# Row maxima of attention scores taken as a + relu(b - a), with key differences made by TensorE

**Profiler page.** One profiled execution on the slowest core, in us unless ns is written; L12 is line 12 of the kernel. 1 busy time (PEld: TensorE's weight loads), 2 busy tenths in 40 slices (PEclk: granted clock), 3 DMA queues, 4 the chain that ended last, 5 costly groups with the idle time before them and its releaser, 6 DMA issues. The chain is left out here.

```text
span 1522.9 us, 24394 instructions
## 1 busy us (share of the span) xinstructions
PE 1327.6 (87%) x6498; PEld 880.4 (58%) x6498; DVE 1080.8 (71%) x5685; ACT 705.4 (46%) x1531; POOL 600.7 (39%) x751
## 2 busy tenths in 40 slices
PE   6756779989998998998899899899897299999996
PEld 2434345555556646555554664554444289998996
DVE  1396998999899899889989989995552623222222
ACT  2323426745754674665566467356454022222221
POOL 5035324234333324424342432341101256666673
PEclk9977889999998999999999999989998599999999
DMA  6201432262162334317035332621711346266551
GB/s 232 72 1 35 100 61 56 71 146 44 35 150 53 71 94 115 64 48 154 31 63 118 85 66 70 138 37 62 161 29 56 133 131 211 73 227 222 198 181 30
DMA packets 91947, 149.42 MB, mean 98 GB/s; under 512 B 34579, under 2 KB 43161, under 8 KB 87737
## 3 DMA queue, kind: packets, MB, share of 16 engines
q1 hardware_dynamic: 73736, 94.97, 26.4%
q0 software_dynamic: 18096, 53.19, 10.7%
HBM read 153.94 MB, written 42.86 MB: 129 GB/s over the span
## 5 line engine op out<-in xcount | busy, mean ns | idle before, releaser
L1079 DVE TENSOR_REDUCE nmax<-fr 128x1 f32<-128x512 f32 x512 | 330.2, 680 | 56.7 <-PE fr L539 56.1
L872 ACT ACTIVATE pt<-fr 128x512 f32<-128x512 f32 x512 | 276.0, 608 | 92.4 <-PE fr L539 89.8
L539 PE MATMUL fr<-ks,qs 128*128 128x512 f32 x512 | 220.6, 485 | 28.5 <-DVE nmax L1079 13.6
L539 PE MATMUL fr<-qs,ks 128*128 128x512 f32 x512 | 205.3, 479 | 19.7 <-DVE nmax L1079 13.0
L1181 POOL TENSOR_TENSOR m<-m,e 128x1024 f32<-128x1024 f32 x32 | 75.8, 2370 | 257.2 <-DVE m L1015 204.6
L539 PEld LDWEIGHTS fr<-qs,ks 128*128 128x128 f32 x512 | 98.3, 202 | 122.2 <-issue 58.9
L539 PEld LDWEIGHTS fr<-ks,qs 128*128 128x128 f32 x512 | 94.2, 197 | 106.2 <-DVE nmax L1079 47.0
L703 PE MATMUL ob<-pt,v 128*32 128x512 f32 x1024 | 139.4, 617 | 0.5 <-ACT pt L872 0.5
L539 PE MATMUL xs<-M,xnT 128*128 128x512 f32 x256 | 126.4, 618 | 1.2 <-ACT xnT L760 1.0
L539 PE MATMUL xt<-VW,pT 128*128 128x256 f32 x512 | 122.7, 395 | 2.6 <-ACT pT L760 1.3
L539 PEld LDWEIGHTS xt<-VW,pT 128*128 128x128 f32 x512 | 99.5, 198 | 19.3 <-ACT hnT L761 4.5
(11 more groups left out here) (188 smaller groups left out, 2620.2 us busy)
## 6 DMA issues: line engine op xcount, KB each, us to landing
parts_d<-parts SPq DMA_DIRECT2D x32, 512.0 KB, 3.5
qs<-parts_d SPq DMA_DIRECT2D x128, 128.0 KB, 4.1
ks<-parts_d SPq DMA_DIRECT2D x128, 128.0 KB, 5.5
xy_d<-xy SPq DMA_DIRECT2D x32, 256.0 KB, 3.4
xyf<-xy_d SPq DMA_DIRECT2D x32, 256.0 KB, 3.2
rows_d<-row SPq DMA_DIRECT2D x32, 256.0 KB, 3.0
xb<-x SPq DMA_DIRECT2D x16, 256.0 KB, 2.8
kbd<-kT_d SPq DMA_DIRECT2D x16, 128.0 KB, 3.1
```

Source lines behind the costliest of these rows:

```text
L539: return pe.matmul(o, l, r, start=first, stop=last)
L872: act.activation(pt[:, t % 2, h, :], fr_bank(b, "st", 16 * g + n)[:, :], ACT.Exp, scale=D ** -0.5)\
L1079: v.tensor_reduce(nmax[:, g % 2, 4 * h + t:4 * h + t + 1], fr_bank(b, "fs", 16 * g + n)[:, :], AX.X, ALU.max, negate=True).then_inc(fr_sig ...
```

**Old kernel.**

- median of 3 runs: 1521.04 us (1520.98 to 1528.2)
- profiled execution, its own time: 1524.69 us
- its span: 1522.9 us
- granted TensorE clock, mean: 0.935 of full speed
- busy in the span: TensorE matmuls: 1327.6 us (87%)
- VectorE: 1080.8 us (71%)
- ScalarE: 705.4 us (46%)
- GpSimd: 600.7 us (39%)

**Reference program.**

```python
hn = _layernorm(x, ln1_g, ln1_b)
q = (hn @ wq + bq).reshape(b, s, NH, D).transpose(0, 2, 1, 3)
k = (hn @ wk + bk).reshape(b, s, NH, D).transpose(0, 2, 1, 3)
v = (hn @ wv + bv).reshape(b, s, NH, D).transpose(0, 2, 1, 3)
scores = jnp.einsum('bhqd,bhkd->bhqk', q, k) / jnp.sqrt(jnp.float32(D))
attn = jax.nn.softmax(scores, axis=-1)
o = jnp.einsum('bhqk,bhkd->bhqd', attn, v)
...
x = x + (o @ wo + bo)
# then layernorm, gate, the chosen expert of 8 (256 -> 1024 -> 256), and the residual
```

**Patch.** The 512 keys of a head are halved. TensorE forms the differences (upper half less lower half) of the projected keys once per batch, by identity and negated identity matmuls; these too are split, stored and loaded. The first pass then writes a = the scores of the lower 256 keys and b - a = the scores of the 256 key differences. ScalarE takes relu(b - a) into SBUF (three buffers), and VectorE adds a and takes the maximum over 256 columns in one instruction. Since max(a, b) = a + relu(b - a), its maximum is the row maximum; the sign is put in later, where ScalarE copies the turned maxima. The key stacks have two slots instead of three and a transfer of their own, `xt` becomes a third bank in the turns of `xs`, and `xn` has two buffers. The table `AT` and `PERIOD` have new values throughout; of them only `PERIOD` is shown.

```diff
-PERIOD = 134.36
+PERIOD = 122.51
...
-NXS, NXT, NFR = 2, 1, 4
-XS_TURN = turns("M", "VW", "sc", "pT")
-XT_TURN = turns("xt", "av", "yt")
+NXS, NFR = 3, 4
+XS_TURN = turns("M", "VW", "sc", "pT", "xt", "av", "yt")
 FR_TURN = turns("proj", "v", "fs", "ct", "st", "ot", "oT", "wo", "zT", "gt")
 PICK_TURN = turns("tk")
-STACK = 16 * 9
+STACK, KEYS = 16 * 9, 16 * 4
+NREL = 3
 NSLOT = 3
 SLOT = (0, 1, 2, 0)
-PROJ = (("q", 0), ("k", 0), ("q", 1), ("k", 1))
+PROJ = (("q", 0), ("k", 0), ("d", 0), ("q", 1), ("k", 1), ("d", 1))
...
-        ks = sa("ks", [P, 4 * NSLOT, S], F32R)
+        ks = sa("ks", [P, 8, S], F32R)
+        kd = sa("kd", [P, 8, S // 2], F32R)
+        diff = sa("diff", [P, 2, S // 2], F32R)
+        unit = sa("unit", [P, P], F32R)
+        minus = sa("minus", [P, P], F32R)
+        over = sa("over", [P, NREL, S // 2])
...
-        xs = [bank(f"xs{n}") for n in range(2)]
-        xt = bank("xt")
+        xs = [bank(f"xs{n}") for n in range(NXS)]
+        xt = xs[2]
...
             def parts_store(b):
-                for n in range(4):
+                for n, (name, mt) in enumerate(PROJ):
                     yield due(b, "ps", n)
-                    base, mt = 2 * (n % 2), n // 2
+                    which = n % 3
                     if n == 0:
                         for slot in range(NSLOT):
                             wait(sp, stack_loaded[slot], STACK * b * SLOT.count(slot))
+                        for q in keys_loaded:
+                            wait(sp, q, KEYS * 2 * b)
                     fr_read(sp, b, "proj", n)
-                    sp.dma_start(parts_d[base:base + 2, mt * P:(mt + 1) * P, :].rearrange("j p s -> p j s"),
-                                 parts[:, n % 2, :, :].bitcast(F32)).then_inc(parts_stored[n % 2], 16)
+                    if name == "d":
+                        dst, src = diff_d[:, mt * P:(mt + 1) * P, :], diff[:, :, :]
+                    else:
+                        dst, src = parts_d[2 * which:2 * which + 2, mt * P:(mt + 1) * P, :], parts[:, which, :, :]
+                    sp.dma_start(dst.rearrange("j p s -> p j s"), src.bitcast(F32)).then_inc(parts_stored[which], 16)
...
+                last = before(b, g, 2, G)
+                if last is not None:
+                    fr_written(sp, last[0], "fs", 16 * last[1] + 15)
+                for which in (0, 2):
+                    sp.wait_ge(parts_stored[which], 32 * b + 16 + 16 * (g // 2))
 
                 def rows(part):
                     return parts_d[part, 64 * g:64 * g + 64, :].rearrange("(h d) s -> d h s", d=D)
 
+                def diff_rows(part):
+                    return diff_d[part, 64 * g:64 * g + 64, :].rearrange("(h d) s -> d h s", d=D)
+
                 for r, part in enumerate((0, 0, 1, 1)):
                     sp.dma_start(qs[D * r:D * r + D, sl, :].bitcast(F32), rows(part)).then_inc(stack_loaded[slot], 16)
-                for r, part in enumerate((2, 3, 2, 3)):
-                    sp.dma_start(ks[D * r:D * r + D, sl, :].bitcast(F32), rows(part)).then_inc(stack_loaded[slot], 16)
+                for r, part in enumerate((0, 1, 0, 1)):
+                    sp.dma_start(kd[D * r:D * r + D, 4 * (g % 2):4 * (g % 2) + 4, :].bitcast(F32), diff_rows(part))\
+                      .then_inc(stack_loaded[slot], 16)
                 sp.dma_start(qs[4 * D:4 * D + 1, sl, :].bitcast(F32).rearrange("o h (t c) -> o (h t) c", c=P),
                              zrow[:, :]).then_inc(stack_loaded[slot], 16)
+
+            def keys_load(b, g):
+                yield due(b, "sk", g)
+                last = before(b, g, 2, G)
+                if last is not None:
+                    fr_written(sp, last[0], "st", 16 * last[1] + 15)
+                sp.wait_ge(parts_stored[1], 32 * b + 16 + 16 * (g // 2))
+                for r, part in enumerate((2, 3, 2, 3)):
+                    sp.dma_start(ks[D * r:D * r + D, 4 * (g % 2):4 * (g % 2) + 4, :].bitcast(F32),
+                                 parts_d[part, 64 * g:64 * g + 64, :].rearrange("(h d) s -> d h s", d=D))\
+                      .then_inc(keys_loaded[g % 2], 16)
...
             def projections(b):
                 for n, (name, mt) in enumerate(PROJ):
                     yield due(b, "proj", n)
                     if n == 0:
-                        xt_read(pe, b, "yt", NT - 1)
+                        xs_read(pe, b, "yt", NT - 1)
+                    if name == "d":
+                        fr_read(pe, b, "proj", n - 1)
+                        o = fr_slot(b, "proj", n)
+                        for j in range(4):
+                            half = slice(S // 2 * (j // 2), S // 2 * (j // 2 + 1))
+                            ins = mm(o[:, 0:S // 2], (minus if j < 2 else unit)[:, :], parts[:, 1, j % 2, half], j == 0, j == 3)
+                        ins.then_inc(fr_full, 1)
+                        continue
                     o = fr_slot(b, "proj", n)
                     for k in range(KT):
                         ins = mm(o[:, :], fw[name][:, k, mt * P:(mt + 1) * P], hnT[:, k, :], k == 0, k == KT - 1)
...
                     if n == 0:
                         pe.wait_ge(stack_loaded[slot], STACK * (b * SLOT.count(slot) + SLOT[:g + 1].count(slot)))
+                        pe.wait_ge(keys_loaded[g % 2], KEYS * (2 * b + g // 2 + 1))
                     o = fr_slot(b, "fs", 16 * g + n)
-                    mm(o[:, :], qs[:, 4 * slot + h, t * P:(t + 1) * P], ks[:, 4 * slot + h, :]).then_inc(fr_full, 1)
+                    left, key = qs[:, 4 * slot + h, t * P:(t + 1) * P], 4 * (g % 2) + h
+                    mm(o[:, 0:S // 2], left, ks[:, key, 0:S // 2])
+                    mm(o[:, S // 2:S], left, kd[:, key, :]).then_inc(fr_full, 1)
...
-                    mm(o[:, :], ks[:, sl, t * P:(t + 1) * P], qs[:, sl, :]).then_inc(fr_full, 1)
+                    mm(o[:, :], ks[:, 4 * (g % 2) + h, t * P:(t + 1) * P], qs[:, sl, :]).then_inc(fr_full, 1)
...
             def parts_high(b):
                 for n, (name, mt) in enumerate(PROJ):
                     yield due(b, "ph", n)
                     fr_written(act, b, "proj", n)
-                    wait(act, parts_stored[n % 2], 16 * (2 * b + n // 2))
-                    copy(parts[:, n % 2, 0, :], fr_bank(b, "proj", n)[:, :], 1.0, cv("b" + name, mt)).then_inc(part_hi, 1)
+                    wait(act, parts_stored[n % 3], 16 * (2 * b + n // 3))
+                    if name == "d":
+                        copy(diff[:, 0, :], fr_bank(b, "proj", n)[:, 0:S // 2]).then_inc(part_hi, 1)
+                        continue
+                    last = before(b, n, 2, 6)
+                    if name == "k" and last is not None:
+                        fr_written(act, last[0], "proj", last[1])
+                    copy(parts[:, n % 3, 0, :], fr_bank(b, "proj", n)[:, :], 1.0, cv("b" + name, mt)).then_inc(part_hi, 1)
...
+            def upper_keys(b, g):
+                for n in range(16):
+                    yield due(b, "ab", 16 * g + n)
+                    fr_written(act, b, "fs", 16 * g + n)
+                    last = before(b, 16 * g + n, NREL, 16 * G)
+                    if last is not None:
+                        fr_read(act, last[0], "fs", last[1])
+                    act.activation(over[:, (16 * g + n + 64 * b) % NREL, :], fr_bank(b, "fs", 16 * g + n)[:, S // 2:S], ACT.Relu)\
+                       .then_inc(relu_ready, 1)
+
             def max_out(b, g):
                 yield due(b, "co", g)
                 fr_written(act, b, "ct", g)
                 wait(act, c_loaded, 16 * (G * b + g))
-                copy(cT[:, :], fr_bank(b, "ct", g)[0:4 * NT, 0:P]).then_inc(fr_signal(b, "ct", g), 1)
+                copy(cT[:, :], fr_bank(b, "ct", g)[0:4 * NT, 0:P], -1.0).then_inc(fr_signal(b, "ct", g), 1)
...
+            v.tensor_copy(unit[:, :], ident[:, :])
+            v.tensor_scalar(minus[:, :], ident[:, :], -1.0, None, ALU.mult)
...
             def parts_low(b):
                 for n, (name, mt) in enumerate(PROJ):
                     yield due(b, "pl", n)
-                    dve.wait_ge(part_hi, 4 * b + n + 1)
-                    v.scalar_tensor_tensor(parts[:, n % 2, 1, :], fr_bank(b, "proj", n)[:, :], cv("b" + name, mt),
-                                           parts[:, n % 2, 0, :].bitcast(F32), ALU.add, ALU.subtract)\
-                     .then_inc(fr_signal(b, "proj", n), 1)
+                    dve.wait_ge(part_hi, 6 * b + n + 1)
+                    o = fr_bank(b, "proj", n)
+                    if name == "d":
+                        ins = v.tensor_tensor(diff[:, 1, :], o[:, 0:S // 2], diff[:, 0, :].bitcast(F32), ALU.subtract)
+                    else:
+                        ins = v.scalar_tensor_tensor(parts[:, n % 3, 1, :], o[:, :], cv("b" + name, mt),
+                                                     parts[:, n % 3, 0, :].bitcast(F32), ALU.add, ALU.subtract)
+                    ins.then_inc(fr_signal(b, "proj", n), 1)
...
             def maxima(b, g):
```

(117 more changed lines are left out.)

**Estimate beforehand.** The prediction took VectorE as the bound: 111 us net off it, at 88% busy, makes 300 us about 273, or 84 us over the 930 us stage, less a few for the start: 81 us, giving 1,440 us, range 1,390 to 1,500.

**After the run.** New time over old: 0.9524, so faster.

The changed kernel takes 1451.69 us (median of 8 runs, 1450.1 to 1453.03), against 1524.08 us for the kernel before in the same comparison: a ratio of 0.9524 (95% interval 0.951 to 0.9538), or 72 us less. The profiled execution has a span of 1453.8 us.

A forecast was written before the change was run, and what follows sets the result against it.

The forecast's parts named there:

- VectorE is the bound of the attention stage before, and shorter maxima give the time back: From about 200 to 1,130 us, where batches overlap: VectorE, busy 277 of 300 us from 500 to 800, is the bound.
- VectorE sheds 0.23 us x 512 = 118 us and takes back 7 us for the differences: 111 us: Row maxima: 0.42 us add-and-maximum replaces 0.65 us reduction, 118 us off VectorE; 16 subtractions return about 7 us.
- bad case: Add-and-maximum needs an accumulator read or runs slowly from PSUM: 0.80 us instead of 0.42, 77 us more, time 1,590 us.
- ScalarE gains 196 us and stands level with VectorE: 512 relus at 0.38 us add 196 us; ScalarE stands at about 242 of the old 300 us, VectorE at 241.
- The split matmul costs TensorE little: First pass: a second short matmul and weight load each, plus 64 difference matmuls; little by back-to-back spacing, but slack is thin.
- With three engines near each other VectorE reaches 88% instead of 92%, and the stage shrinks by 84 us: From 200 to 1,130 us: 241 us of VectorE work takes about 273 us instead of 300, or 9%: 84 us.
- Fill, drain and experts stay: Outside the overlapped stage: fill, drain and the 303 us of experts keep their time.

**Why the prediction was right, and where its terms were off.**

The prediction was 1,440 us, between 1,390 and 1,500, faster; the measured time is 1451.69 us. The direction and the range hold, and the mechanism does in the main: VectorE's work fell by what was forecast. The waits that came in its place were nearly twice as long as forecast, and the forecast has no term for TensorE's clock. Point by point:

- *VectorE is the bound of the attention stage before, and shorter maxima give the time back.* Shown in the main. With only the reductions cut to 256 columns in the kernel before, 127 us of VectorE's work went and the time fell by 51 us, so 40% of it was on the path. With the old 512-column reduction and single matmul put back into the new order, and the relus dropped, the kernel took 1529.47 us, 1.0019 times the kernel before. So the main cause of the 72 us is the shorter work of VectorE for each row maximum. The new order with the old maximum saves nothing; the shorter maximum saves 75 us in the new order, and its stand-in, the halved reduction, 51 us in the old one. About 20 us thus come only with both together.
- *VectorE sheds 0.23 us x 512 = 118 us and takes back 7 us for the differences: 111 us.* Right: VectorE's busy time fell by 117 us. The maximum needs a second record on VectorE, a read of the accumulator of 82 ns behind each add-and-maximum, which the prediction named only in its bad case, where the maximum was to cost 77 us more in all. It came, and cost next to nothing, because it begins together with the next instruction: from start to start a combine (the add-and-maximum over 256 columns) with its read took 0.345 us, a plain reduction of 256 columns 0.331 us, so the reads cost about 7 us in all. To add up the records, 42.6 us for the reads, would charge six times that. The Trainium skill, in "Vector Engine (DVE) Microarchitecture Reference", section 3.10, "State that persists across instructions", lists the accumulator as state that a separate instruction reads out. This trace agrees, with 512 of them.
- *ScalarE gains 196 us and stands level with VectorE.* Its busy time grew by 156 us; the new records alone add up to 183.6 us for the relus and 6.1 us for the differences, but they overlap others. Near to level it stood in busy time (239 us against VectorE's 272 us in 500 to 800 us), but not as a bound: with the relus cut from 384 to 177 ns the time fell by 7 us.
- *The split matmul costs TensorE little.* Right, and by the right reading: back to back the two halves start 0.12 us apart, 0.24 us for a pair, as one of 512 columns took, though the busy records of the first pass grew from 221 to 319 us.
- *With three engines near each other VectorE reaches 88% instead of 92%, and the stage shrinks by 84 us.* This is the term that was mis-sized. From the first to the last maximum VectorE's work fell by 116 us, from 845.7 to 729.5, but its idle time grew by 51 us, from 100 to 151, so the stretch shrank by 65 us. The forecast's 84 us left 111 - 84 = 27 us for that growth. VectorE was 88% busy in 200 to 500 us and 91% in 500 to 800, as forecast, but 76% in 800 to 1,030, where TensorE was 96% busy; the forecast carried one share over the whole stage. The start 7 us earlier makes up for part of the loss.
- *Fill, drain and experts stay.* The experts' 303 us did; what follows the last maximum is 3 us longer.

The prediction's bad case, an add-and-maximum of 0.80 us, has a slip in its sum: 77 us more on 1521 us is 1,598 us, not 1,590. Nothing else hangs on it.

The granted clock is the part that the forecast left out. Between the first and the last maximum it stood at the lower level, 1.2 GHz, for 72 us in the kernel before and for 17 us in the changed one, for 17 us with the halved reduction in the old order, and for 126 us with the old maximum in the new order. Each shortening of the maxima thus raised the clock as well. At most half of the time at the lower level is lost, if TensorE is on the path throughout. By that estimate the clock's share is up to 27 us of the 72, and up to 55 us of the 75 within the new order. The same estimate gives the new order a handicap of up to 27 us against the kernel before. No run held the clock fixed while the maximum changed, so how much of the gain went by way of it stays open. Not tried either is the new mechanism in the old order, where its new steps would have needed places of their own.

What bounds the kernel now is not one engine. Adding a matmul of 256 columns to every tile, 61 us of TensorE, cost 27 us (0.44 of it); taking 107 us from VectorE gave 31 us (0.29); taking 90 us from ScalarE gave 7 us (0.08). The first figure is for work added and the others for work removed, so they don't rank TensorE against VectorE: with 61 us removed from TensorE, at a lower clock, nothing was gained. TensorE's 99% busy could be read as a full engine, and is not: added work of 61 us fitted in by more than half. That stretches which wait for VectorE alternate with stretches which wait for TensorE would fit these figures; it was not tested by itself.

**What to carry to other kernels.**

A reduction of a wide PSUM tile on the busiest engine can be halved by handing the other half, as a difference, to an idle engine and joining both in one fused pass. Price a pass, and a split matmul too, by the distance of the starts of back-to-back records, and not by the sum of their lengths: here the accumulator reads had 43 us of records and cost about 7 us. Don't carry the busy share of one window over a whole stage; the stage's end waited more than its middle. And when work is taken from TensorE as a test, look at its granted clock: add work as the counter-test before calling the engine no bound.

**What the runs showed of the hardware.**

Less work for TensorE did not make it free earlier. Leaving out 512 matmuls of 256 columns, about 61 us at their spacing, left the time at 1452.75 us, and the granted clock fell from 0.99 to 0.93 over 200 to 500 us: it was down to 0.50, that is 1.2 GHz, for 14 us in every batch. In the 4 us in which it began to fall TensorE had issued 15 matmuls, waiting for VectorE's maxima between some of them; in the same place of the changed kernel it issued 24, and the clock was at the lower level for about 3 us only. In the Trainium skill, "TensorE: Matmul & The Clock Gate", section "What's actually happening", the lower level is the default and activity releases it. These runs agree in direction: the kernel with the added matmuls had a clock of 1.00 where the one with fewer had 0.93.

The accumulator read lasted 71 to 99 ns and began together with the next instruction, with no idle time ahead of it. The fused pass over 256 columns with one operand in PSUM took 417 ns, as the plain addition of 256 columns did (415 ns). Back to back, each of these records ends about 0.08 us after the next one has begun.
